# Fourier transforms of an early-fusion kernel: a bank for the second transposes, copies spread over six steps, and V filled by GpSimd

## The chip, the cores and the metric

The kernel is one program on one core of a Trainium2 chip. The metric is the device time in microseconds. TensorE (PE in the rows) multiplies and transposes, VectorE (DVE) and ScalarE (ACT) copy its results out of PSUM, GpSimd (POOL) fills buffers, and SyncE (SP) issues the DMAs. PSUM has 8 banks of 512 floats in each of 128 partitions, and the Fourier part uses them all.

## The reference

A batch of 32 images of 64 x 64 goes through a Fourier neural operator; its output joins 128 text tokens of width 64 and then runs through attention, slice attention, a recurrence and a mixture of experts. Only the operator is touched by the change:

```python
v = h @ p_w + p_b                               # h: image and two grid planes; 32 channels
for i in range(4):
    x_ft = rfft2(v)                             # 12 x 24 modes are kept
    out_ft[:, :, :12, :12]  = einsum('bixy,ioxy->boxy', x_ft[:, :, :12, :12], W1)
    out_ft[:, :, -12:, :12] = einsum('bixy,ioxy->boxy', x_ft[:, :, -12:, :12], W2)
    v = irfft2(out_ft) + einsum('bcxy,cd->bdxy', v, w_w[i]) + w_b[i]
    v = batch_norm(v)                           # relu after it, except in the last layer
```

## The kernel before

All of v lives in the SBUF tensor V: 128 partitions are 4 images x 32 channels, and 8 groups q of 4 images stand beside each other, 4096 points each. The transforms are matrix products with cosine tables. One after the other run: a forward transform of the images alone (`pe_forward` with `first=True`), the lift to 32 channels, and four layers of mixing of the modes (line 401), inverse transform with batch norm statistics (lines 440 to 523), and, after the first three, a forward transform of V (`first=False`, 8 groups).

**The forward transform** is a pipeline in steps t, 8 of them to a group of images; s is the step within a group. The order of the instructions on each engine is the order of the loops below, so an instruction that waits holds up all behind it.

- TensorE in step t: four transposes of a piece of V (`turn`, line 230); the product along y of the piece two steps back (`along_y`, line 241); in steps s = 3, 4, 5 a third each of the second transposes, for the group before (`turn_y1`, line 251); in step s = 7 the product along x (`along_x`, line 258), whose result lies in PSUM banks 5 to 7.
- VectorE: `vb` (line 323) copies each `turn` out of PSUM into one of three buffers; `t1` (line 328) copies each third of `turn_y1`, in its steps s = 4, 5, 6; `xs` (line 288) copies half of the result of `along_x` into XS, 8 copies to a group.
- ScalarE: `ready` (line 297) applies batch norm and relu to a piece of V four steps ahead of `turn`; `y1` (line 303) copies two results of `along_y` into the buffer Y1, at odd steps; `xs` (line 291) copies the other 8 parts of the result.

Banks 0 to 2 hold `turn`, 3 and 4 `along_y`, and 5 to 7 first `turn_y1`, a bank for each third, and then `along_x`. So the first `turn_y1` waits for all 16 XS copies of the group before. The XS copies run in steps s = 0, 1, 2 after their `along_x`, 3, 3 and 2 on each of both engines.

One more wait matters. Y1 holds one group. The `y1` of step s = 3 is the first to write into it for the next group, and it waits until all three `turn_y1` have read it:

```python
if u % 4 == 0 and not first:
    act.wait_ge(s_t1p, (n0 + u // 4) * 3)
```

On TensorE the third `turn_y1` is issued in step s = 5, two steps after; the `along_y` of step s = 6 waits for this `y1`. After the last `turn`, `keep_clock` puts a 512-column product into each step.

**Filling V.** V must hold the images, two grid planes and a row of ones in 5 rows of each 64, and zeros in the others, before the first inverse transform reads it. GpSimd zeroes partitions 32 to 63 and 96 to 127 (line 673), and SyncE's queue loads the rest: the images (2 rows, line 188), the grid (3 rows, line 189) and zeros from DRAM (25 and 2 rows, lines 190 and 191), each for both halves of the partitions; groups 0 to 6 first, and group 7 after the lift, since its place in V holds the lift's tables. TensorE waits for the 16 loads and the 4 fills ahead of the first inverse transform. A barrier of SyncE, TensorE, ScalarE and VectorE stands between the lift and the first mixing; SyncE reaches it when it has issued all loads.

Of the kernel before, what the change touches and what calls it, by code (L numbers as in the profile page):

```python
# [15 lines left out]
P = 128  # L16
# [63 lines left out]
def fourier_operator(nc, barrier, ps, x, y_img, s_yout, d, step0):  # L80
# [68 lines left out]
    def sync_program(sp):  # L149
        n = 0  # L150
        sp.dma_start(V0[0:B, 0, :], x).then_inc(s_x, 16)
        for dst, src in ((ident, d["ident"]), (fy, d["fy"]), (fx, d["fx"])):
            sp.dma_start(dst[:], src).then_inc(s_x, 16)
        sp.wait_ge(s_zero, 4)
        sp.dma_start(V0[B:B + 3, 0, :], d["grid"]).then_inc(s_x, 16)
        for dst, src in ((lifts, d["lifts"]), (ix, d["ix"]), (iy, d["iy"]), (avg4, d["avg4"])):
            sp.dma_start(dst[:] if dst is not lifts else dst, src).then_inc(s_const, 16); n += 1
        for r in range(2):
            t, c = P // 2 * r, slice(P // 2 * r, P // 2 * (r + 1))
            sp.dma_start(lift[t:t + 2, c], d["lift"][2 * r:2 * r + 2, c]).then_inc(s_const, 16)  # L160
            sp.dma_start(lift[t + 2:t + 5, c], d["lift"][QB:QB + 3, c]).then_inc(s_const, 16)
            n += 2

        def layer_weights(l):

            sp.dma_start(W[:].rearrange("p k x c -> p (k x c)"), d["modes"][bass.ds(l, 1)].rearrange("l p n -> (l p) n")).then_inc(s_w, 16)
        def conv_weights(l):
            sp.dma_start(conv[:], d["w_blocks"][bass.ds(l, 1)].rearrange("l c e -> (l c) e")).then_inc(s_lay, 16)
        conv_weights(0)
        sp.wait_ge(s_qzero, 1)  # L170
        for b in range(QB):
            c = slice(C * b, C * (b + 1))
            for k, name in enumerate(("w_b", "bn_g", "bn_b")):
                sp.dma_start(pv[c, k, :], d[name]).then_inc(s_const, 16)
            sp.dma_start(qone[c, b:b + 1], d["q_w"]).then_inc(s_const, 16)
            n += 4
        for h in QUARTERS:
            sp.dma_start(qb[h.start:h.start + QB, 0:1], d["q_b4"]).then_inc(s_const, 16); n += 1
        assert n == NDMA, n
        layer_weights(0)  # L180

        def v_rows(q0, q1):

            n = q1 - q0
            for r in range(2):
                t = P // 2 * r
                rows = x[QB * q0:QB * q1, :].rearrange("(q b) n -> b q n", b=QB)[2 * r:2 * r + 2]
                sp.dma_start(V[t:t + 2, q0:q1, :], rows).then_inc(s_rows, 16)
                sp.dma_start(V[t + 2:t + 5, q0:q1, :], d["grid"].unsqueeze(1).broadcast_to([3, n, XY])).then_inc(s_rows, 16)
                sp.dma_start(V[t + 5:t + 30, q0:q1, :], d["zero"].unsqueeze(1).broadcast_to([25, n, XY])).then_inc(s_rows, 16)  # L190
                sp.dma_start(V[t + 30:t + 32, q0:q1, :], d["zero"][0:2].unsqueeze(1).broadcast_to([2, n, XY])).then_inc(s_rows, 16)
        v_rows(0, NQ - 1)
        sp.wait_ge(s_xr, NQ)
        v_rows(NQ - 1, NQ)
        barrier(sp, step0 + 1)
        for l in range(L - 1):
            sp.wait_ge(s_mix, MIXED * (l + 1))
            layer_weights(l + 1)
            sp.wait_ge(s_sum, NQ * NSUB * (l + 1))
            conv_weights(l + 1)  # L200
        for j in range(NQ // 4):
            for r in range(2):
                sp.wait_ge(s_qv, NSUB // 2 * j + 2 * (r + 1))
                sp.wait_ge(s_qw, NSUB // 2 * j + 2 * (r + 1))
                for g, h in enumerate(QUARTERS):
                    row, part = B // 2 * j + QB * g, slice(XY // 2 * r, XY // 2 * (r + 1))
                    sp.dma_start(y_img[row:row + QB, part], QO[h.start:h.start + QB, j, part]).then_inc(s_yout, 16)
# [13 lines left out]
    def pe_forward(pe, n0, nq, source, first):  # L221
        def turn(t):
            q, s = divmod(t, NSUB)
            if not first:
                pe.wait_ge(s_v, NSUB * (n0 - 1) + t + 1)
            if not first or t >= 3:
                pe.wait_ge(s_vb, NSUB * n0 + t - 2)
            for j in range(4):
                piece = slice(512 * s + P * j, 512 * s + P * (j + 1))
                mm = pe.transpose(ps[:, t % 3, P * j:P * (j + 1)], source[:, q, piece], ident[:])  # L230
            mm.then_inc(s_tr, 1)

        def along_y(t):
            k = t % 2
            pe.wait_ge(s_vb, NSUB * n0 + t + 1)
            if k == 0 and (not first or t >= 4):
                pe.wait_ge(s_y1, NSUB // 2 * n0 + t // 2 - 1)
            for j in range(4):
                c = 48 * (4 * k + j)
                for h in QUARTERS:  # L240
                    mm = pe.matmul(ps[h, 3 + t // 2 % 2, c:c + 48], VB[t % 3][:, j, h], fy[:], start=True, stop=True)  # L241
            mm.then_inc(s_f1, 1)

        def turn_y1(q, g):
            if g == 0:
                pe.wait_ge(s_y1, NSUB // 2 * (n0 + q + 1))
                if not first:
                    pe.wait_ge(s_xa, (n0 + q + NQ - 1) * 8)
                    pe.wait_ge(s_xd, (n0 + q + NQ - 1) * 8)
            for j in range(4):  # L250
                mm = pe.transpose(ps[:, 5 + g, P * j:P * (j + 1)], Y1[:, 4 * g + j, :], ident[:])  # L251
            mm.then_inc(s_t1p, 1)

        def along_x(q):
            pe.wait_ge(s_t1, (n0 + q + 1) * 3)
            for j in range(KY):
                for h in HALVES:
                    mm = pe.matmul(ps[h, 5 + j // 4, 96 * (j % 4):96 * (j % 4) + 96], T1[:, j, h], fx[:], start=True, stop=True)  # L258
            mm.then_inc(s_f2, 1)

        for t in range(NSUB * (nq + 1)):
            q, s = divmod(t - NSUB, NSUB)
            if t < NSUB * nq:
                turn(t)
            if 2 <= t < NSUB * nq + 2:
                along_y(t - 2)
            if q >= 0 and 3 <= s <= 5:
                turn_y1(q, s - 3)
            if t >= NSUB * nq + 2 and not first:
                keep_clock(pe, 0, 1)  # L270
            if q >= 0 and s == 7:
                along_x(q)
        if not first:
            keep_clock(pe, 0, 6)
# [8 lines left out]
    def xs_copy(op, q, b, h, c, bank=5):  # L283
# [3 lines left out]
        dst = XS[r:r + 32].rearrange("p (g k) x s b -> p g k (x s) b", g=3)[:, :, :, :, QB * q + (b ^ 2 * (q % 2))]  # L287
        return op(dst, src)  # L288

    def act_copy(dst, src):  # L290
        return nc.scalar.activation(dst, src, ACT.Copy)  # L291

    def act_forward(act, n0, nq, first):
# [4 lines left out]
        def y1(u):  # L298
            act.wait_ge(s_f1, NSUB * n0 + 2 * u + 2)
            if u % 4 == 0 and not first:  # L300
                act.wait_ge(s_t1p, (n0 + u // 4) * 3)
            src = ps[:, 3 + u % 2, 0:384].rearrange("p (t k m) -> p t k m", t=8, k=KY)
            nc.scalar.activation(y1_view(u % 4), src, ACT.Copy).then_inc(s_y1, 1)
        def xs(q, part):
            act.wait_ge(s_f2, n0 + q + 1)
            for b, h, c in xs_parts()[:8][part]:
                xs_copy(act_copy, q, b, h, c).then_inc(s_xa, 1)
        for t in range(-4, NSUB * (nq + 1) + 3):
# [2 lines left out]
            if t >= 3 and t % 2 == 1 and (t - 3) // 2 < nq * NSUB // 2:  # L311
                y1((t - 3) // 2)
            q, s = divmod(t - 2 * NSUB, NSUB)
            if not first and q >= 0 and s < 3:
                xs(q, slice(3 * s, 3 * s + 3))

    def dve_forward(dve, n0, nq, first):
        def vb(t):
            dve.wait_ge(s_tr, NSUB * n0 + t + 1)

            if t >= 3:
                dve.wait_ge(s_f1, NSUB * n0 + t - 2)
            nc.vector.tensor_copy(VB[t % 3].rearrange("p t n -> p (t n)"), ps[:, t % 3, :]).then_inc(s_vb, 1)  # L323
        def t1(q, g):
            dve.wait_ge(s_t1p, (n0 + q) * 3 + g + 1)
            if g == 0 and q:
                dve.wait_ge(s_f2, n0 + q)
            nc.vector.tensor_copy(T1[:, 4 * g:4 * g + 4, :].rearrange("p k n -> p (k n)"), ps[:, 5 + g, :]).then_inc(s_t1, 1)
        def xs(q, part):
            dve.wait_ge(s_f2, n0 + q + 1)  # L330
            for b, h, c in xs_parts()[8:][part]:
                xs_copy(nc.vector.tensor_copy, q, b, h, c).then_inc(s_xd, 1)
        for t in range(NSUB * (nq + 1) + 3):
# [3 lines left out]
            if 0 <= q < nq and 4 <= s <= 6:  # L337
                t1(q, s - 4)
            q, s = divmod(t - 2 * NSUB, NSUB)
            if not first and q >= 0 and s < 3:  # L340
                xs(q, slice(3 * s, 3 * s + 3))

# [87 lines left out]
    def pe_inverse(pe, m):  # L432
# [47 lines left out]
        pe.wait_ge(s_oa, OCOPIES * (m + 1))  # L480
        pe.wait_ge(s_od, OCOPIES * (m + 1))
        pe.wait_ge(s_lay, 16 * m + 16)
        pe.wait_ge(s_rows, 16 * 16)
        pe.wait_ge(s_vzero, 4)
        for q in range(2):
            turn_o(q); along_x(q, 0); along_x(q, 1)
        for n in range(4):
# [178 lines left out]
    def gpsimd_program(pool):  # L666
        nc.gpsimd.memset(V0[B:2 * B, 0, :], 0.0).then_inc(s_zero, 1)
        pool.wait_ge(s_zero, 4)
        for part in (slice(0, NQ - 1), slice(NQ - 1, NQ)):
            if part.start:  # L670
                pool.wait_ge(s_xr, NQ)
            for rows in (slice(C, 2 * C), slice(3 * C, P)):
                nc.gpsimd.memset(V[rows, part].rearrange("p q n -> p (q n)"), 0.0).then_inc(s_vzero, 1)

    return ctx, dict(sync=sync_program, tensor=tensor_program, scalar=scalar_program, vector=vector_program,
                     gpsimd=gpsimd_program), step0 + 3 * L, own
# [1697 lines left out]
```

## Time and profile before

| | |
|---|---|
| Median of 3 runs | 2646.31 us (2643.15 to 2651.16) |
| Time of the profiled execution | 2643.97 us, its span 2642.1 us |
| TensorE, matmuls | 2032.6 us busy, 77% of the span |
| TensorE, weight loads | 1568.1 us, 59% |
| VectorE | 1558.7 us, 59% |
| ScalarE | 1068.8 us, 40% |
| GpSimd | 138.5 us, 5% |
| Mean granted TensorE clock | 0.861 of full |

The span is what the profiler recorded between the first and the last instruction; the 1.9 us beside it lie around the program. No engine is busy all the time, so the time is set by chains of waits that differ from stage to stage. The Fourier operator takes the first 1,160 us or so of the span.

### The profile page before, as it was taken

To read this page: it belongs to the slowest core of one execution; us is meant where nothing else is said; L and a number is where in the kernel's file an instruction comes from. 1 tells how busy PE (TensorE), PEld (TensorE's weight loads), DVE (VectorE), ACT (ScalarE), POOL (GpSimd) and SP (SyncE) were. 2 spreads that over 40 slices of the span, in tenths; PEclk is the share of its full clock that TensorE was granted. 3 is DMA by queue.
4 is the path that set the end of the run, shared out by engine and by line. 5 is a ranking of instruction groups with operands and counts; after the bars stand their busy time and mean duration, and the time that the engine had idled before them with its cause. 6 is when DMAs were issued, how large, how long until landed. Compare 5 with 4: busy or idle time off the path is not lost. (4 is left out here: it accounts for less than half of the span.)

```text
span 2642.1 us, 63476 instructions
## 1 busy us (share of the span) xinstructions
PE 2032.6 (77%) x28163; PEld 1568.1 (59%) x28163; DVE 1558.7 (59%) x3417; ACT 1068.8 (40%) x1902; POOL 138.5 (5%) x83
## 2 busy tenths in 40 slices
PE   5489778987889877975886677766777777756997
PEld 3366656666665665634665465645666666655775
DVE  7456666666666666645555554454666666664454
ACT  6435665557545765432322323333221222222332
POOL 7100000000000000001000000000000000011000
PEclk8789888998889988997988889888887887775998
DMA  3200001000010000011000000000000000000001
GB/s 132 86 7 3 3 3 37 2 3 2 2 37 2 3 3 2 1 26 43 1 1 1 1 1 1 1 1 1 2 2 2 2 2 2 2 1 1 1 1 24
DMA packets 20796, 29.60 MB, mean 11 GB/s; under 512 B 16773, under 2 KB 18822, under 8 KB 19401
## 3 DMA queue, kind: packets, MB, share of 16 engines
q1 hardware_dynamic: 20524, 25.55, 3.3%
q8 instruction: 223, 3.65, 0.6%
q14 instruction: 49, 0.40, 0.1%
HBM read 23.45 MB, written 2.10 MB: 10 GB/s over the span
## 5 line engine op out<-in xcount | busy, mean ns | idle before, releaser
L575 ACT ACTIVATE fno_V<-ps,fno_wb_col 128x512 f32<-128x512 f32 x256 | 164.3, 687 | 211.1 <-DVE fno_XS L523 211.1
L523 DVE BATCH_NORM_STATS2 fno_XS<-ps 128x6 f32<-128x512 f32 x256 | 165.8, 690 | 132.3 <-PE ps L475 132.3
L323 DVE COPY fno_stage<-ps 128x512 f32<-128x512 f32 x200 | 137.8, 691 | 132.5 <-PE ps L230 127.7
L291 ACT ACTIVATE fno_XS<-ps 32x288 f32<-32x288 f32 x256 | 171.7, 671 | 43.9 <-PE ps L258 35.4
L288 DVE COPY fno_XS<-ps 32x288 f32<-32x288 f32 x256 | 172.0, 672 | 28.0 <-PE ps L258 17.9
L475 PEld LDWEIGHTS ps<-fno_iy,fno_XS 48*128 48x128 f32 x2048 | 124.2, 187 | 104.3 <-issue 104.3
L297 ACT ACTIVATE fno_V<-fno_V,fno_agg 128x512 f32<-128x512 f32 x192 | 148.3, 807 | 4.0 <-DVE fno_agg L559 2.6
L475 PE MATMUL ps<-fno_iy,fno_XS 48*128 48x128 f32 x2048 | 148.7, 285 | 0.0
L472 PE MATMUL ps<-fno_V,fno_conv 64*64 64x512 f32 x1024 | 140.2, 617 | 0.7
L230 PE MATMUL ps<-fno_ident,fno_V 128*128 128x128 f32 x768 | 134.6, 304 | 0.0
L241 PE MATMUL ps<-fno_fy,fno_stage 128*32 128x48 f32 x6400 | 117.3, 219 | 13.4 <-DVE fno_stage L323 7.2
L251 PE MATMUL ps<-fno_ident,fno_stage 128*128 128x128 f32 x300 | 65.4, 358 | 79.8 <-DVE fno_XS L288 66.1
L1493 PEld LDWEIGHTS ps<-weights,moe_ht 128*128 128x128 f32 x768 | 106.8, 195 | 32.6 <-issue 2.3
L241 PEld LDWEIGHTS ps<-fno_fy,fno_stage 128*32 128x32 f32 x6400 | 90.1, 117 | 52.9 <-issue 40.1
L1481 PE MATMUL ps<-moe_XTA,weights 128*128 128x384 f32 x256 | 114.0, 528 | 7.1 <-DVE H L1476 7.1
L1486 ACT ACTIVATE moe_ht<-ps 128x384 f32<-128x384 f32 x128 | 62.9, 491 | 133.5 <-PE ps L1481 133.5
L1141 PE MATMUL ps<-sl_xb,sl_w 128*128 128x130 f32 x384 | 63.4, 344 | 66.3 <-DVE sl_w L1132 66.3
L410 DVE COPY fno_stage<-ps 32x192 f32<-32x192 f32 x192 | 91.2, 475 | 27.3 <-PE ps L401 21.4
L1141 PEld LDWEIGHTS ps<-sl_xb,sl_w 128*128 128x128 f32 x384 | 61.9, 257 | 73.0 <-DVE sl_w L1132 73.0
L230 PEld LDWEIGHTS ps<-fno_ident,fno_V 128*128 128x128 f32 x768 | 96.3, 155 | 11.6 <-issue 1.5
L291 ACT ACTIVATE fno_stage<-ps 32x192 f32<-32x192 f32 (+1 forms) x193 | 93.5, 485 | 22.2 <-PE ps L401 17.6
L1493 PE MATMUL ps<-weights,moe_ht 128*128 128x64 f32 x768 | 102.4, 271 | 0.0
(377 smaller groups left out, 4262.6 us busy)
## 6 DMA issues: line engine op xcount, KB each, us to landing
fno_W<-in_modes SPq DMA_DIRECT2D x4, 2304.0 KB, 9.0
fno_V<-in_zero SPq DMA_DIRECT2D x2, 2800.0 KB
out<-H SPq DMA_DIRECT2D x6, 256.0 KB, 4.7
H<-in_txt SPq DMA_DIRECT2D x4, 256.0 KB, 5.1
fno_V<-in_zero SPq DMA_DIRECT2D x2, 400.0 KB
fno_V<-in_grid SPq DMA_DIRECT2D x2, 336.0 KB
fno_XS<-in_x SPq DMA_DIRECT2D x1, 512.0 KB
fno_V<-in_lifts SPq DMA_DIRECT2D x1, 512.0 KB
```

The costliest lines, as they stand in the source:

```text
L230: mm = pe.transpose(ps[:, t % 3, P * j:P * (j + 1)], source[:, q, piece], ident[:])
L241: mm = pe.matmul(ps[h, 3 + t // 2 % 2, c:c + 48], VB[t % 3][:, j, h], fy[:], start=True, stop=True)
L288: return op(dst, src)
L291: return nc.scalar.activation(dst, src, ACT.Copy)
L297: act.activation(v, v, ACT.Relu, bias=shift, scale=scale).then_inc(s_v, 1)
L323: nc.vector.tensor_copy(VB[t % 3].rearrange("p t n -> p (t n)"), ps[:, t % 3, :]).then_inc(s_vb, 1)
L472: pe.matmul(bank[e][HALVES[r ^ e], :], conv[h, h], V[h, 2 * p + e, 512 * s:512 * (s + 1)], start=True, stop=False, skip_group_check=True)
L475: mm = [pe.matmul(bank[e][:, P * j:P * (j + 1)], G2[64 * e:64 * e + HK, s, j, :], iy[64 * e:64 * e + HK, :], start=False, stop=True, skip_ ...
L523: nc.vector.bn_stats(stats[:, unit(p, s, e), :], ps[:, 4 + 2 * (s % 2) + e, :]).then_inc(s_st, 1)
L575: act.activation(V[:, 2 * p + e, 512 * s:512 * (s + 1)], ps[:, 4 + 2 * (s % 2) + e, :], ACT.Identity, bias=wb_col[:]).then_inc(s_vw, 1)
L1141: mm = pe.matmul(bank(k, hp // 2)[:, q:q + 2 * (D + 1)], w[k][:, c, P * hp:P * (hp + 1)], xb[k][:, c].rearrange("p b e -> p (b e)"), start ...
L1493: mm = pe.matmul(ps[:, 3 * k + c, D * e:D * (e + 1)], ht[e % 2][:, P * c:P * (c + 1)], w2[:, D * e:D * (e + 1)], start=True, stop=True)
```

## The change

The diff, cut to its core:

```diff
@@ sync_program
                 sp.dma_start(V[t + 2:t + 5, q0:q1, :], d["grid"]...)
-                sp.dma_start(V[t + 5:t + 30, q0:q1, :], d["zero"]...).then_inc(s_rows, 16)
-                sp.dma_start(V[t + 30:t + 32, q0:q1, :], d["zero"][0:2]...).then_inc(s_rows, 16)
+        sp.wait_ge(s_vzero, 1)
         v_rows(0, NQ - 1)
-        sp.wait_ge(s_xr, NQ)
+        sp.wait_ge(s_vzero, 2)
         v_rows(NQ - 1, NQ)
@@ pe_forward
         def turn(t):
-            if not first or t >= 3:
-                pe.wait_ge(s_vb, NSUB * n0 + t - 2)
+            if not first or t >= 2:
+                pe.wait_ge(s_vb, NSUB * n0 + t - 1)
-                mm = pe.transpose(ps[:, t % 3, ...
+                mm = pe.transpose(ps[:, t % 2, ...
         def along_y(t):
-                    mm = pe.matmul(ps[h, 3 + t // 2 % 2, ...
+                    mm = pe.matmul(ps[h, 2 + t // 2 % 2, ...
         def turn_y1(q, g):
             if g == 0:
                 pe.wait_ge(s_y1, NSUB // 2 * (n0 + q + 1))
-                if not first:
-                    pe.wait_ge(s_xa, (n0 + q + NQ - 1) * 8)
-                    pe.wait_ge(s_xd, (n0 + q + NQ - 1) * 8)
+            if not first or g:
+                pe.wait_ge(s_t1, 3 * (n0 + q) + g)
-                mm = pe.transpose(ps[:, 5 + g, ...
+                mm = pe.transpose(ps[:, 4, ...
         def along_x(q):
             pe.wait_ge(s_t1, (n0 + q + 1) * 3)
+            if not first:
+                pe.wait_ge(s_xa, (n0 + q + NQ - 1) * 8)
+                pe.wait_ge(s_xd, (n0 + q + NQ - 1) * 8)
@@ xs_share, used by both act_forward and dve_forward for every step
+    def xs_share(q, s, nq):
+        if q == nq - 1:
+            return slice(3 * s, 3 * s + 3) if s < 3 else slice(0, 0)
+        return slice(2 * s, 2 * s + 2) if s < 2 else slice(s + 2, s + 3)
@@ pe_inverse
-        pe.wait_ge(s_rows, 16 * 16)
-        pe.wait_ge(s_vzero, 4)
+        pe.wait_ge(s_rows, 16 * 8)
@@ gpsimd_program
-            for rows in (slice(C, 2 * C), slice(3 * C, P)):
-                nc.gpsimd.memset(V[rows, part]...).then_inc(s_vzero, 1)
+            nc.gpsimd.memset(V[:, part]...).then_inc(s_vzero, 1)
```

In words: `turn` has banks 0 and 1, `along_y` 2 and 3, `turn_y1` bank 4 alone, so each third waits until `t1` has copied the one before; `along_x` keeps 5 to 7 and is now what waits for the XS copies of the group before. These run 2, 2, 1, 1, 1, 1 in steps s = 0 to 5 on each engine, and for the last group 3, 3, 2 as before. The copies of ScalarE in step s = 3 stand behind its `y1` of that step, those of s = 4 and 5 behind it too. GpSimd zeroes all 128 partitions of V in two fills, and SyncE loads 8 pieces after the fills.

## Rows read from the trace of the kernel before

**Rows 1.** Longest waits, 84 to 140 us: who for whom, us in total, times, longest.

```profile
PE ps L440 <- DMA fno_V<-in_zero: 26.9, 1, 26.9
```

**Rows 2.** Instructions in order of time, 83 to 150 us: start, duration, engine, line.

```profile
84.84 1.13 PE L217 MATMUL ps<-fno_stage,fno_ident 128*128 128x512 f32 x2 [1.40 <-SPq L2192]
...
135.77 1.50 PE L440 MATMUL ps<-fno_ident,fno_stage 128*112 128x128 f32 x6 [26.92 <-DMA fno_V<-in_zero]
```

**Rows 3.** The same view, TensorE alone, second layer.

```profile
437.40 0.84 PE L440 MATMUL ps<-fno_ident,fno_stage 128*112 128x128 f32 x6 [3.06 <-ACT fno_stage L291]
438.56 0.94 PE L452 MATMUL ps<-fno_ix,fno_XS 48*128 48x128 f32 x12 [0.32 <-DVE fno_XS L517]
440.56 1.66 PE L452 MATMUL ps<-fno_ix,fno_XS 48*128 48x128 f32 x12 [1.06 <-ACT fno_XS L571]
```

**Rows 4.** The same view, GpSimd alone, 0 to 240 us.

```profile
6.24 48.04 POOL L673 MEMSET fno_V<- 32x28672 f32 x2 [2.01 <-DVE fno_XS L644]
66.78 7.07 POOL L673 MEMSET fno_V<- 32x4096 f32 x2 [12.51 <-PE ps L355]
```

**Rows 5.** Groups of instructions by line, GpSimd: busy us, mean ns of one.

```profile
L1404 POOL MEMSET moe_XTA<- 64x6144 f32 x1 | 5.2, 5212 | 0.2 <-SPq L2197 0.2
```

**Rows 6.** Busy time of each engine in stretches, then granted clock, DMA share, GB/s.

```profile
28.00:66.00 38.00, 23.86 (x43) 11.20 (x42) 36.22 (x52) 36.56 (x53) 26.22 (x2) 0.66 0.32 122
90.00:105.00 15.00, 11.20 (x354) 9.90 (x348) 14.06 (x31) 14.30 (x30) 0.00 (x0) 1.00 0.14 58
...
303.25:309.50 6.25, 5.21 (x80) 4.46 (x80) 3.38 (x6) 1.18 (x2) 0.00 (x0) 0.50 0.01 3
```

**Rows 7.** Longest waits in the first layer's forward transform, 256 to 420 us.

```profile
ACT fno_stage L303 <- PE ps L251: 36.1, 7, 6.3
```

**Rows 8.** TensorE in order of time, same stretch: products along x of four of the groups.

```profile
275.86 2.20 PE L258 MATMUL ps<-fno_fx,fno_stage 128*64 128x96 f32 x48
...
367.98 2.20 PE L258 MATMUL ps<-fno_fx,fno_stage 128*64 128x96 f32 x48
...
385.80 2.20 PE L258 MATMUL ps<-fno_fx,fno_stage 128*64 128x96 f32 x48
...
402.10 2.20 PE L258 MATMUL ps<-fno_fx,fno_stage 128*64 128x96 f32 x48
```

**Rows 9.** Instructions in order of time, 300 to 345 us: one period of the pipeline.

```profile
305.18 1.06 PE L230 MATMUL ps<-fno_ident,fno_V 128*128 128x128 f32 x4
...
306.27 0.69 DVE L323 COPY fno_stage<-ps 128x512 f32<-128x512 f32 x1 [1.40 <-PE ps L230]
...
312.67 2.20 PE L258 MATMUL ps<-fno_fx,fno_stage 128*64 128x96 f32 x48
...
314.80 0.66 PE L230 MATMUL ps<-fno_ident,fno_V 128*128 128x128 f32 x4
...
315.50 0.69 DVE L323 COPY fno_stage<-ps 128x512 f32<-128x512 f32 x1 [2.50 <-PE ps L230]
...
316.22 2.06 DVE L288 COPY fno_XS<-ps 32x288 f32<-32x288 f32 x3
...
318.43 2.00 ACT L291 ACTIVATE fno_XS<-ps 32x288 f32<-32x288 f32 x3
...
320.46 0.81 ACT L297 ACTIVATE fno_V<-fno_V,fno_agg 128x512 f32<-128x512 f32 x1
...
323.27 0.87 PE L251 MATMUL ps<-fno_ident,fno_stage 128*128 128x128 f32 x4 [3.68 <-DVE fno_XS L288]
...
327.79 0.66 PE L251 MATMUL ps<-fno_ident,fno_stage 128*128 128x128 f32 x4
...
328.03 0.68 DVE L328 COPY fno_stage<-ps 128x512 f32<-128x512 f32 x1
...
328.55 0.49 ACT L303 ACTIVATE fno_stage<-ps 128x384 f32<-128x384 f32 x1 [5.11 <-PE ps L251]
...
330.72 2.20 PE L258 MATMUL ps<-fno_fx,fno_stage 128*64 128x96 f32 x48
```

More of the change, by code:

```diff
@@ L189, in v_rows @@
                 sp.dma_start(V[t + 2:t + 5, q0:q1, :], d["grid"].unsqueeze(1).broadcast_to([3, n, XY])).then_inc(s_rows, 16)
-                sp.dma_start(V[t + 5:t + 30, q0:q1, :], d["zero"].unsqueeze(1).broadcast_to([25, n, XY])).then_inc(s_rows, 16)
-                sp.dma_start(V[t + 30:t + 32, q0:q1, :], d["zero"][0:2].unsqueeze(1).broadcast_to([2, n, XY])).then_inc(s_rows, 16)
+        sp.wait_ge(s_vzero, 1)
         v_rows(0, NQ - 1)
-        sp.wait_ge(s_xr, NQ)
+        sp.wait_ge(s_vzero, 2)
         v_rows(NQ - 1, NQ)
@@ L225, in turn @@
                 pe.wait_ge(s_v, NSUB * (n0 - 1) + t + 1)
-            if not first or t >= 3:
-                pe.wait_ge(s_vb, NSUB * n0 + t - 2)
+            if not first or t >= 2:
+                pe.wait_ge(s_vb, NSUB * n0 + t - 1)
             for j in range(4):
                 piece = slice(512 * s + P * j, 512 * s + P * (j + 1))
-                mm = pe.transpose(ps[:, t % 3, P * j:P * (j + 1)], source[:, q, piece], ident[:])
+                mm = pe.transpose(ps[:, t % 2, P * j:P * (j + 1)], source[:, q, piece], ident[:])
             mm.then_inc(s_tr, 1)
@@ L240, in along_y @@
                 for h in QUARTERS:
-                    mm = pe.matmul(ps[h, 3 + t // 2 % 2, c:c + 48], VB[t % 3][:, j, h], fy[:], start=True, stop=True)
+                    mm = pe.matmul(ps[h, 2 + t // 2 % 2, c:c + 48], VB[t % 3][:, j, h], fy[:], start=True, stop=True)
             mm.then_inc(s_f1, 1)
@@ L246, in turn_y1 @@
                 pe.wait_ge(s_y1, NSUB // 2 * (n0 + q + 1))
-                if not first:
-                    pe.wait_ge(s_xa, (n0 + q + NQ - 1) * 8)
-                    pe.wait_ge(s_xd, (n0 + q + NQ - 1) * 8)
+            if not first or g:
+                pe.wait_ge(s_t1, 3 * (n0 + q) + g)
             for j in range(4):
-                mm = pe.transpose(ps[:, 5 + g, P * j:P * (j + 1)], Y1[:, 4 * g + j, :], ident[:])
+                mm = pe.transpose(ps[:, 4, P * j:P * (j + 1)], Y1[:, 4 * g + j, :], ident[:])
             mm.then_inc(s_t1p, 1)
@@ L301, in y1 @@
                 act.wait_ge(s_t1p, (n0 + u // 4) * 3)
-            src = ps[:, 3 + u % 2, 0:384].rearrange("p (t k m) -> p t k m", t=8, k=KY)
+            src = ps[:, 2 + u % 2, 0:384].rearrange("p (t k m) -> p t k m", t=8, k=KY)
             nc.scalar.activation(y1_view(u % 4), src, ACT.Copy).then_inc(s_y1, 1)
         def xs(q, part):
-            act.wait_ge(s_f2, n0 + q + 1)
+            if part.start == 0 and part.stop:
+                act.wait_ge(s_f2, n0 + q + 1)
             for b, h, c in xs_parts()[:8][part]:
@@ L313, in act_forward @@
             q, s = divmod(t - 2 * NSUB, NSUB)
-            if not first and q >= 0 and s < 3:
-                xs(q, slice(3 * s, 3 * s + 3))
+            if not first and q >= 0:
+                xs(q, xs_share(q, s, nq))
     def dve_forward(dve, n0, nq, first):
@@ L322, in vb @@
                 dve.wait_ge(s_f1, NSUB * n0 + t - 2)
-            nc.vector.tensor_copy(VB[t % 3].rearrange("p t n -> p (t n)"), ps[:, t % 3, :]).then_inc(s_vb, 1)
+            nc.vector.tensor_copy(VB[t % 3].rearrange("p t n -> p (t n)"), ps[:, t % 2, :]).then_inc(s_vb, 1)
         def t1(q, g):
@@ L327, in t1 @@
                 dve.wait_ge(s_f2, n0 + q)
-            nc.vector.tensor_copy(T1[:, 4 * g:4 * g + 4, :].rearrange("p k n -> p (k n)"), ps[:, 5 + g, :]).then_inc(s_t1, 1)
+            nc.vector.tensor_copy(T1[:, 4 * g:4 * g + 4, :].rearrange("p k n -> p (k n)"), ps[:, 4, :]).then_inc(s_t1, 1)
         def xs(q, part):
-            dve.wait_ge(s_f2, n0 + q + 1)
+            if part.start == 0 and part.stop:
+                dve.wait_ge(s_f2, n0 + q + 1)
             for b, h, c in xs_parts()[8:][part]:
@@ L339, in dve_forward @@
             q, s = divmod(t - 2 * NSUB, NSUB)
-            if not first and q >= 0 and s < 3:
-                xs(q, slice(3 * s, 3 * s + 3))
+            if not first and q >= 0:
+                xs(q, xs_share(q, s, nq))
     def pe_lift(pe):
@@ L671, in gpsimd_program @@
                 pool.wait_ge(s_xr, NQ)
-            for rows in (slice(C, 2 * C), slice(3 * C, P)):
-                nc.gpsimd.memset(V[rows, part].rearrange("p q n -> p (q n)"), 0.0).then_inc(s_vzero, 1)
+            nc.gpsimd.memset(V[:, part].rearrange("p q n -> p (q n)"), 0.0).then_inc(s_vzero, 1)
     return ctx, dict(sync=sync_program, tensor=tensor_program, scalar=scalar_program, vector=vector_program,
```

## The prediction

> **What bounds the kernel now.** I read the waits by stretch first. Between 84 and 140 us one wait stands out: TensorE's first transposes of the inverse transform wait 26.9 us for a load of zeros into V [rows 1]. In order of time they start at 135.77, so the mixing had ended at 108.85 [rows 2]; in the second layer, where V needs no fill, the same place has a gap of 3.06 us [rows 3].
>
> The forward transforms come next, three of eight groups. I took the product along x as the mark of a group. From group 0 to group 5 the marks stand at 275.86 and 367.98, so a period is 92.12 / 5 = 18.42 us; the sixth takes 17.82, the last 16.30 [rows 8]. Inside a period [rows 9] no engine is full. After the product (312.67) VectorE copies 8 parts of XS and 3 pieces of V; only then, at 323.27, may the first second-transpose start, after 3.68 us of idling. The three take to 327.79, and the next product starts at 330.72. ScalarE meanwhile waits up to 6.3 us in front of `y1` (line 303) for the second transposes, 36.1 us in seven times [rows 7]: that is the Y1 wait at step s = 3.
>
> The clock belongs to it: after the idle stretch TensorE runs at the half level, 0.50 of 2.4 GHz, through 303.25 to 309.50, although it works 5.21 of these 6.25 us [rows 6]. The product along x always stood at the full level: all shown take 2.20 us [rows 8].
>
> **The fill of V.** GpSimd's two fills of 28,672 elements took 48.04 us, 24.0 each [rows 4], and 6144 elements over 64 partitions took 5.21 us, 0.85 ns an element, against 0.84 over 32 [rows 4, 5]: the partitions cost nothing, as far as these rows go. One fill of all 128 then ends at 6.24 + 24.0 = 30.3 us; if it grew with the partitions from 64 on, it would be 54.3. The loads left are 4 of 7 groups: per half, 2 and 3 rows of 7 x 16 KB. In 90 to 105 us the queue moved 58 GB/s with 0.14 of 16 engines, 2.2 of them, so 26 GB/s an engine or 0.63 us for 16 KB [rows 6]. Two engines that carry 7 + 7 pieces of either half need 28 x 0.63 = 18 us, and all in all, spread over no more than two, (28 + 42) / 2 x 0.63 = 22 us: landed at 48 to 53, or at 77 with the slow fill. Group 7's fill starts at 66.78, is 3.5 us long instead of 7.07, and its loads (10 pieces) land before 80. The first inverse transform wants them at 112. That cover is 30 us thick.
>
> The share of 0.14 shows two engines at work. The Trainium skill (DMA: Bandwidth & Descriptors, Rules for kernel authors) says that an outermost dimension below 16 confines a whole DMA to at most that many engines; by it the loads of 2 and 3 rows that stay are the worst shaped of all, and the sum would still be the 18 to 22 us above.
>
> The wait leaves the path: 26.92 - 3.06 = 23.9 us, and the transposes and products behind it get 1.1 us back, since at 437.4 they begin at the full level (0.94 us for 12, later 1.66 at the half level, [rows 3]). Costs ahead of it: in the first forward transform the three second transposes now alternate with their copies. Each of two more rounds costs a copy of 0.68 and 0.7 from transposes to copy (314.80 to 315.50) [rows 9] less the half already there, +1.7 us in all, and the third `turn` waits for its bank (0.7 + 0.69 us, where two turns take 1.0), +0.4. Of these 2.1 us 1.4 is hidden, because TensorE stood 1.40 us at the barrier for SyncE's issues [rows 2], which shrink. Sum: -25.0 + 0.7, -24.3 us.
>
> **A period of the forward transform**, counted from the start of a product along x, with durations of [rows 9], first with the clock at the full level. VectorE gets its first piece of V at 2.83 (315.50 - 312.67). Up to the first `t1` it now has 5 pieces of 0.69, 6 XS copies of 0.69 (2.06 / 3) and the `t1` itself, 0.68: 8.26, so the first third is copied at 11.1. Only then may the second `turn_y1` go. Behind it are queued on TensorE the next `turn` and everything else: 0.5 for the transposes, 0.7 to the copy, 0.69 + 0.68 for `vb` and `t1`, 2.6 us: third `turn_y1` at 13.7. Before it was at 327.79 - 312.67 = 15.1. So 1.4 us is won here.
>
> It is lost again on ScalarE. `y1` of step 3 starts 0.76 us after the third `turn_y1` (327.79, 328.55). Behind it are now queued three XS copies, and between them two `ready` and the next `y1`: 2 x 0.49 + 3 x 0.67 + 2 x 0.81 = 4.6 us. The product along x waits for the last of them. Third `turn_y1` to product: 0.76 + 4.6 + 0.14 = 5.5 us, where it was 330.72 - 327.79 = 2.93. Period: 13.7 + 5.5 = 19.1 us, against 16.5 by the same count of the old order, which really took 18.42 with its stretches at the half level.
>
> Now the clock. TensorE's work in a period is 12 us; the rest lies in two gaps of 2.3 us (in front of the second `turn_y1` and of the product) with short bursts between. The nearest rows: a gap of 3.68 us was followed by the half level in every period; in the lift, gaps of 2 to 4 us kept the mean at 0.66 [rows 6]. And now the gap lies in front of the longest piece, the product. At the half level, 12 matmuls went from 0.94 to 1.66 us with their fixed ends in both [rows 3]; per column it is twice, so I put the product at 2.13 + 1.85, the first `turn` and its copy at 1.09 for 0.70 (305.18 to 306.27) [rows 9], and the two later hand-overs at 0.4 each: +3.0 us if all falls at the half level, a period of 22.1. Bounds 19.1 and 22.1; I take 21.2, as about two thirds of the products should meet the half level. That is +2.8 a period, 13.9 for five.
>
> The sixth period has no `ready` left behind step 3, -1.5: 19.7, +1.9. Group 0 has no XS copies; its second and third `turn_y1` wait for `t1`, +1.0 each, +0.4 for the third `turn`: +2.4. The last group gains, since its second transposes no longer wait for the XS copies (now beside them): from 16.3 to between 11.7 and 13.6, I take 13.1, -3.2. Per layer 13.9 + 1.9 + 2.4 - 3.2 = +15.0; three layers +45.0.
>
> Against the profiled execution: 2643.97 - 24.3 + 45.0 = 2664.7; the median of the runs lies 2.3 above that execution, so 2667 us.
>
> **The rivals.**
>
> Full clock (chance 0.20). The gaps are shorter than the 3.68 us that preceded each fall, so TensorE may stay at the full level. A layer is 5 x (19.1 - 18.42) - 0.3 + 2.4 - 4.6 = +0.9; 2643.97 - 24.3 + 2.7 + 2.3 = 2625: faster. It decides at a period of 19.9 us, where three layers cost what the fill gives.
>
> Half level everywhere (0.12). Against the gaps speaks what the lift shows: 0.66 in the mean with TensorE busy 23.86 of 38 us [rows 6]. 22.1 a period: 18.4 + 2.8 + 2.4 - 2.7 = +20.9 a layer, 2685 us. The Trainium skill (TensorE: Matmul & The Clock Gate, A second HAM failure mode: psum-queue depth-cycling) tells of a kernel whose short idles between groups of matmuls, as it cycled PSUM buffers, made the clock swing between its levels; it speaks against a single bank that is handed back and forth, and by it this is the case. The lift's rows agree with it.
>
> The copies do not end last (0.10). If ScalarE got through its tail while TensorE is still at `turn` and `along_y`, the third `turn_y1` would be followed by the old 2.93 us: period 16.6, -12.5 a layer, 2584 us. Against it: 4.6 us of queued work is more than 2.93, and ScalarE idles before the `y1`, not behind it [rows 7, 9].
>
> The loads still come too late (0.03): the forwards as forecast and the 24 us kept, 2691.
>
> **Numbers.** The forecast has 0.55, its own range 2650 to 2683, with periods from 20.1 to 22. A change within 0.3% (8 us) can't be told from none. Of the forecast 0.05 lies below 2654, where also some of the full-clock case ends up (0.05). So slower 0.50 + 0.12 + 0.03, same 0.10, faster 0.15 + 0.10. The range leaves out the 0.10 at 2584 and the highest few: 2618 to 2687.
>
> **What would show it.** First transposes of the inverse at about 112 us behind a gap of 3 us: fill right. A wait of TensorE at line 258 for ScalarE's XS copies, some 2 us, in groups 1 to 6 of each forward, and at line 251 for `t1`: the chain is right. Period marks 21 us apart and products along x of 3.5 to 4 us: the clock is right. Products of 2.2 us and 19 us apart would be the first rival; 17 apart with no wait at line 258, the third. I am wrong in the mechanism if ScalarE's `y1` of step 3 doesn't wait, or if the wait in front of line 258 names VectorE.

## The result and the profile after

The changed kernel takes 2658.61 us (median of 17 runs, 2649.87 to 2666.18) where the kernel before took 2650.45 (17 runs beside them, 2643.15 to 2660.84). The ratio is 1.0032, with a 95% interval of 1.0018 to 1.0046: slower by 0.3%, some 5 to 12 us. The forecast was slower, 2667 from a base of 2646.3: right in sign and inside its range, 2.5 times too large as a difference (20.7 us for 8.2). As a time it is off by 8.4 us and not by 12.5, because the kernel before came out 4.1 us slower over 17 runs than over the 3 of the forecast; that is luck.

The two profiled executions differ by more than the medians: 2664.72 us with a span of 2662.9, against 2643.97 with 2642.1. They are single executions: two of the 17 runs of before were faster than its profiled one, and one of the 17 of after was slower than its own. So the profiles are read here for places and durations; the size comes from the medians.

| Stretch (us, from the two profiles) | Before | After | Difference |
|---|---|---|---|
| Start to the first mixing | 85.9 | 91.1 | +5.2 |
| First mixing to first inverse transform | 49.9 | 26.0 | -23.9 |
| Mixing, layers 2 to 4 | 77.8 | 77.8 | 0.0 |
| Inverse transforms of layers 1 to 3 | 365.4 | 363.7 | -1.7 |
| Three forward transforms of V | 461.8 | 497.4 | +35.6 |
| Last inverse transform to the end | 1601.3 | 1606.8 | +5.6 |

The last line is code that the change does not touch; in the ten kernels below it took between 1591.9 and 1604.0 us. It is a measure of how far two single executions can lie apart where the code is the same.

**The fill.** In order of time, GpSimd and TensorE up to the first inverse transform (start, duration, engine, line):

```profile
6.25 24.01 POOL L680 MEMSET fno_V<- 128x28672 f32 x1 [2.01 <-DVE fno_XS L652]
...
21.46 0.66 PE L249 MATMUL ps<-fno_ident,fno_stage 128*128 128x128 f32 x4 [0.78 <-DVE fno_stage L336]
...
24.52 4.11 PE L259 MATMUL ps<-fno_fx,fno_stage 128*64 128x96 f32 x48 [0.78 <-DVE fno_stage L336]
...
90.08 1.10 PE L216 MATMUL ps<-fno_stage,fno_ident 128*128 128x512 f32 x2 [0.34 <-PEq L2199]
...
91.11 2.87 PE L410 MATMUL ps<-fno_XS,fno_W 64*32 64x64 f32 x96
...
117.12 0.84 PE L449 MATMUL ps<-fno_ident,fno_stage 128*112 128x128 f32 x6 [3.05 <-ACT fno_stage L298]
```

One fill of 128 partitions took 24.01 us, as much as one of 32 [rows 4]. The last row answers to the one with 26.92 us behind the load of zeros [rows 2]: the wait is 3.05 us now, for ScalarE, the same as in the second layer [rows 3]. But it stands at 117.12, not at 112: the product along x of the first forward transform took 4.11 us, where it took 2.20 before, and the first mixing begins at 91.11. The same two places in the kernel before:

```profile
22.55 2.20 PE L258 MATMUL ps<-fno_fx,fno_stage 128*64 128x96 f32 x48 [1.11 <-DVE fno_stage L328]
...
85.90 2.87 PE L401 MATMUL ps<-fno_XS,fno_W 64*32 64x64 f32 x96
```

**The forward transforms.** The waits of the first one, 240 to 420 us (who for whom, us in total, times, longest):

```profile
ACT fno_stage L310 <- PE ps L249: 46.3, 7, 7.3
...
PE ps L249 <- DVE fno_stage L336: 20.4, 15, 2.2
...
PE ps L259 <- issue: 7.1, 5, 1.4
```

The first answers to ScalarE's 36.1 us in front of `y1` [rows 7]: longer now. The second is new, the second transposes waiting for the copy of the one before, in the place of the waits for XS copies. The third is the wait in front of the product along x (line 259); the view names no releaser for it, so it must be found in order of time. One period, same columns as [rows 9]:

```profile
300.71 2.20 PE L259 MATMUL ps<-fno_fx,fno_stage 128*64 128x96 f32 x48 [1.41 <-issue]
...
303.54 0.69 DVE L331 COPY fno_stage<-ps 128x512 f32<-128x512 f32 x1 [4.30 <-PE ps L229]
...
311.21 0.68 DVE L336 COPY fno_stage<-ps 128x512 f32<-128x512 f32 x1
...
311.94 0.66 PE L249 MATMUL ps<-fno_ident,fno_stage 128*128 128x128 f32 x4 [2.23 <-DVE fno_stage L336]
...
314.42 1.11 PE L249 MATMUL ps<-fno_ident,fno_stage 128*128 128x128 f32 x4 [0.88 <-DVE fno_stage L336]
...
315.63 0.49 ACT L310 ACTIVATE fno_stage<-ps 128x384 f32<-128x384 f32 x1 [6.36 <-PE ps L249]
316.15 0.69 ACT L298 ACTIVATE fno_XS<-ps 32x288 f32<-32x288 f32 x1
...
319.74 0.64 ACT L298 ACTIVATE fno_XS<-ps 32x288 f32<-32x288 f32 x1
...
320.48 3.69 PE L259 MATMUL ps<-fno_fx,fno_stage 128*64 128x96 f32 x48 [1.44 <-issue]
```

Counted from the product at 300.71: VectorE's first piece at 2.83, its first `t1` from 10.5 to 11.2, the second `turn_y1` at 11.23 after a gap of 2.23, the third at 13.71, `y1` of step 3 at 14.92, and ScalarE's last XS copy ends at 319.74 + 0.64 = 320.38, 0.10 ahead of the next product. That is the chain forecast. One place differs by the clock: `y1` starts 1.21 us after the third `turn_y1`, where 0.76 was forecast, since the transposes take 1.11 us for 0.66. Then the clock (busy times of the engines in stretches, the granted clock third from the end):

```profile
300.70:312.00 11.30, 8.25 (x233) 6.66 (x233) 8.12 (x13) 8.39 (x13) 0.00 (x0) 1.00 0.01 3
312.50:320.50 8.00, 5.68 (x115) 4.42 (x113) 4.03 (x7) 4.69 (x8) 0.00 (x0) 0.55 0.01 3
320.50:324.00 3.50, 3.50 (x48) 3.48 (x48) 0.00 (x0) 2.61 (x4) 0.00 (x0) 0.56 0.02 5
```

After the gap the clock is at the half level, 1.2 GHz, and in this period it stays there into the next product, which takes 3.69 us. Of the 24 products of the three forwards 11 took 2.9 us or more (up to 4.11), and 13 took 2.2 or little above. A period was 20.6, 21.1 and 20.6 us in the three layers (five periods each), where it had been 18.4.

### The profile page after: what moved, and what is told of

It reads as the page before. It is cut to its first block and busy times, and to the rows that moved or that the text cites. A ratio compares the mean times of both kernels' runs of the same rounds, so it can differ in the third digit from the quotient of the medians.

```text
span 2662.9 us, 63490 instructions
## 1 busy us (share of the span) xinstructions
PE 2068.1 (78%) x28163; PEld 1595.2 (60%) x28163; DVE 1560.2 (59%) x3417; ACT 1075.5 (40%) x1902; POOL 111.1 (4%) x81
## 5 line engine op out<-in xcount | busy, mean ns | idle before, releaser
L229 PE MATMUL ps<-fno_ident,fno_V 128*128 128x128 f32 x768 | 142.8, 317 | 15.3 <-DVE fno_stage L331 14.8
L240 PE MATMUL ps<-fno_fy,fno_stage 128*32 128x48 f32 x6400 | 125.5, 228 | 0.9 <-ACT fno_stage L310 0.9
L240 PEld LDWEIGHTS ps<-fno_fy,fno_stage 128*32 128x32 f32 x6400 | 96.4, 123 | 41.8 <-issue 40.5
L310 ACT ACTIVATE fno_stage<-ps 128x384 f32<-128x384 f32 x100 | 48.7, 487 | 159.7 <-PE ps L249 138.3
L249 PE MATMUL ps<-fno_ident,fno_stage 128*128 128x128 f32 x300 | 59.2, 329 | 64.3 <-DVE fno_stage L336 62.9
```

The source lines that it names most:

```text
L229: mm = pe.transpose(ps[:, t % 2, P * j:P * (j + 1)], source[:, q, piece], ident[:])
L240: mm = pe.matmul(ps[h, 2 + t // 2 % 2, c:c + 48], VB[t % 3][:, j, h], fy[:], start=True, stop=True)
```

## The experiments

Each kernel was timed beside the kernel before on the same chip; the ratios are to that.

**The fill alone.** The forward transforms of before, the fill of after.

```diff
-                sp.dma_start(V[t + 5:t + 30, ...], d["zero"]...)
-                sp.dma_start(V[t + 30:t + 32, ...], d["zero"][0:2]...)
+        sp.wait_ge(s_vzero, 1)
+            nc.gpsimd.memset(V[:, part]...).then_inc(s_vzero, 1)
```

> The forward transforms of the kernel before, with the new fill of V alone (GpSimd zeroes all of V, no loads of zeros). My theory: the 26.9 us wait at the first inverse transform goes and the 5 us that the changed kernel loses up to the first mixing are not there, since they come from its first forward transform: first mixing at 84 us, first inverse transposes at about 111 to 112 us, the whole kernel 24 to 25 us shorter, a ratio of 0.991 to the kernel before. Rival (the 5 us belong to the fill: GpSimd's write to 128 partitions slows the copies of the lift beside it): first mixing at 88 to 91 us, ratio 0.993. Rival (gain given back later): ratio 1.0.

2628.33 us, ratio 0.9938 (0.9919 to 0.9957). TensorE in order of time:

```profile
85.11 2.87 PE L400 MATMUL ps<-fno_XS,fno_W 64*32 64x64 f32 x96
...
111.09 0.84 PE L439 MATMUL ps<-fno_ident,fno_stage 128*112 128x128 f32 x6 [2.98 <-ACT fno_stage L290]
```

The first mixing is at 85.1 and the inverse transform at 111.1, 24.7 us earlier than before: the 5 us at the start are not the fill's. The median moved by less, 11 to 21 us. In the profile 4.0 us of the gain are missing again in the forward transforms (465.8 for 461.8 us), whose code is the same. That they start at another time against the changes of the clock may be the reason; no run shows it.

**The forward transforms alone.** The change with the old fill.

> The changed forward transforms with the old fill and its loads of zeros. My theory: the three forward transforms of V cost 28 to 36 us together, and the slower lift is hidden behind the loads, so the whole is 28 to 36 us longer, a ratio of 1.011 to 1.013, periods between products along x of 20 to 21 us as in the changed kernel. Rival (the two parts work on each other, the forwards are slow only by where they now fall in time): a ratio below 1.005.

2678.09 us, ratio 1.0125 (1.0104 to 1.0146): +33 us, in the expected 28 to 36. The three forwards take 496.6 us in the profile and the periods are 20.6 to 20.8 us. The profiled execution is the fastest of its five, 14 us below their median; its untouched last stretch took 1591.9 us, 9.4 less than in the kernel before. The two halves of the change add up to 16.7 us with an uncertainty of some 7.5, and the whole shows 5 to 12: the two overlap, so it is not shown that the halves work on each other. The gap in front of the first inverse transform shows how the slower start (first mixing at 91.28) hides behind the old loads:

```profile
131.36 1.50 PE L450 MATMUL ps<-fno_ident,fno_stage 128*112 128x128 f32 x6 [17.08 <-DMA fno_V<-in_zero]
```

It starts 4.4 us earlier than in the kernel before (135.77), so the zeros also came in earlier here; no run shows why.

**ScalarE's copies ahead of its waiting `y1`.** All else as changed.

```diff
@@ act_forward
-                xs(q, xs_share(q, s, nq))
+                xs(q, slice(3 * s, 3 * s + 3) if s < 3 else slice(0, 0))
```

> The changed kernel, but ScalarE makes its XS copies 3, 3, 2 in steps 0 to 2, ahead of the y1 that waits for the second transposes; VectorE's stay spread. My theory (ScalarE's copies behind that y1 hold the product along x): no wait of TensorE at the product for ScalarE, third second-transpose at 13.7 us after the product as now, product 2.9 to 3.5 us behind it, period 16.6 to 17.6 instead of 20.6: about 55 us less than the changed kernel, ratio 0.980 to 0.984 to the kernel before. Rival (the single bank and VectorE's chain set the period): period stays 19.5 to 20.6, ratio 1.000 to 1.003.

2621.93 us, ratio 0.9905 (0.9879 to 0.9930): some 34 us less than the changed kernel by the two ratios, and faster than the kernel before. The wait at the product is gone:

```profile
331.95 2.20 PE L259 MATMUL ps<-fno_fx,fno_stage 128*64 128x96 f32 x48
...
345.64 1.12 PE L249 MATMUL ps<-fno_ident,fno_stage 128*128 128x128 f32 x4 [0.91 <-DVE fno_stage L336]
...
350.18 2.91 PE L259 MATMUL ps<-fno_fx,fno_stage 128*64 128x96 f32 x48
```

The third second-transpose still starts 13.69 us after the product, and the next product stands 4.54 behind it, without idling. It takes 4.54 and not 2.93 since the pieces between run at the half level (1.12 us for what takes 0.66). So the cause in ScalarE's queue holds, and the size was missed: ratio 0.9905, not 0.980 to 0.984, and period 18.7 (five of each layer, the three layers' mean), not 16.6 to 17.6. What was left out is the half level between the third second-transpose and the product, and in part in the product (2.91 us, in every second group). The three forwards take 465.3 us in this profile, no less than the 461.8 of the kernel before: by the profiles, what this kernel has ahead of that one is the fill.

**Both engines' copies early.** 3, 3, 2 on both.

```diff
@@ xs_share
-        if q == nq - 1:
+        if True:
             return slice(3 * s, 3 * s + 3) if s < 3 else slice(0, 0)
```

> The changed kernel, but both engines make their XS copies 3, 3, 2 in steps 0 to 2. My theory: ScalarE no longer holds the product, but VectorE reaches its first copy of a second transpose after 8 instead of 6 XS copies, 1.4 us later: period 18 at full clock, 18.5 to 19.5 with its stretches at the half level; ratio 0.990 to 0.994. Rival (the spread of VectorE's copies is worth nothing): the same as with ScalarE's copies early alone, 0.980 to 0.984.

2659.85 us, ratio 1.0051 (1.0030 to 1.0071). The direction is the expected one, but both ranges were missed (ratio 0.990 to 0.994, period 18.5 to 19.5): the period is 20.07 us, and VectorE's spread is worth 38 us by the two medians, more than I gave it. TensorE in order of time:

```profile
298.12 2.62 PE L259 MATMUL ps<-fno_fx,fno_stage 128*64 128x96 f32 x48
...
305.00 0.63 PE L229 MATMUL ps<-fno_ident,fno_V 128*128 128x128 f32 x4 [1.07 <-DVE fno_stage L331]
...
307.80 0.63 PE L229 MATMUL ps<-fno_ident,fno_V 128*128 128x128 f32 x4 [1.11 <-DVE fno_stage L331]
...
313.52 1.11 PE L249 MATMUL ps<-fno_ident,fno_stage 128*128 128x128 f32 x4 [0.91 <-DVE fno_stage L336]
...
318.06 2.88 PE L259 MATMUL ps<-fno_fx,fno_stage 128*64 128x96 f32 x48
```

The third second-transpose is at 15.4 us, 1.7 later than with the spread copies (1.4 forecast), and from there to the next product it is 4.54 us again, at the half level, for 2.93; the product itself is partly slow. Two banks for `turn` show here: TensorE waits 1.1 us twice for VectorE's copy. With the copies at the same steps as in the kernel before (period 18.4), the new banks cost 1.6 us a period.

**The first forward transform with the old banks.** All else as changed.

```diff
@@ pe_forward, act_forward, dve_forward
-            if not first or g:
+            if not first:
                 pe.wait_ge(s_t1, 3 * (n0 + q) + g)
-                mm = pe.transpose(ps[:, 4, ...
+                mm = pe.transpose(ps[:, 5 + g if first else 4, ...
-   ps[:, t % 2, ...   ps[:, 2 + t // 2 % 2, ...
+   ps[:, t % (3 if first else 2), ...   ps[:, (3 if first else 2) + t // 2 % 2, ...
```

> The changed kernel, but the first forward transform, of the images alone, uses the banks of the kernel before (a bank for each second transpose). My theory (the alternation of second transposes and copies there lowers the clock for the product along x and the lift): product at 22.6 instead of 24.5 us and in 2.2 instead of 4.1 us, first mixing at 84 to 86 us instead of 91.1; 5 to 6 us less than the changed kernel, ratio 1.001. Rival (the lift is slow for another reason): first mixing stays at 90 to 91 us.

2654.11 us, ratio 1.0023 (1.0001 to 1.0046). By the ratios the gain is 2.4 us, where 5 to 6 were expected; either is inside the uncertainty. In the profile it is plain:

```profile
22.22 2.20 PE L259 MATMUL ps<-fno_fx,fno_stage 128*64 128x96 f32 x48 [1.11 <-DVE fno_stage L336]
...
84.24 2.87 PE L410 MATMUL ps<-fno_XS,fno_W 64*32 64x64 f32 x96
```

The product takes 2.20 us instead of 4.11, the first mixing begins at 84.2 instead of 91.1.

**The two together.**

> The changed kernel with ScalarE's XS copies 3, 3, 2 ahead of its waiting y1, and the first forward transform with the banks of before. The two effects should add: 0.9905 from the first alone, 4 to 6 us more from the second: ratio 0.988 to 0.989, period 18.7 us.

2619.18 us, ratio 0.9888 (0.9844 to 0.9932), period 18.7 us: they add, as far as this resolves.

**TensorE kept at work in its gaps**, in two lengths, and for two kernels. Added products of 128 columns go into columns of a bank that hold nothing at that moment, and nothing reads them.

```diff
+        def warm(bank, n):
+            for _ in range(n):
+                pe.matmul(ps[:, bank, 384:512], ident[:], stage[:, 4608:4736], start=True, stop=True)
@@ along_x(q), behind its wait for s_t1
+                warm(4, 12)
@@ ahead of turn_y1, step s = 4, while pieces of V remain
+                    warm(2 + (t - 2) // 2 % 2, 16)
```

On the changed kernel, 16 and 12 products:

> The changed kernel, with TensorE kept at work in its two gaps: 16 products of 128 columns into an unused part of a bank ahead of the second of the second transposes, and 12 ahead of the product along x, in each group; their results are read by nothing. My theory (the clock's fall costs 1.5 of the 20.6 us of a period, the rest is the chain through ScalarE): TensorE stays at the full level, all products along x take 2.2 us, the period is 19.1 to 19.4 us and still ends with ScalarE's copies; some 22 to 27 us less than the changed kernel, ratio 0.993 to 0.996 to the kernel before. Rival (the half level lies beside other work and costs nothing, the added products stand in the way): ratio 1.003 or more.

2680.54 us, ratio 1.0113 (1.0081 to 1.0146): slower, against my expectation. All products along x of the three forwards took 2.2 us, so the clock was kept, but I had sized the filling wrongly: in order of time

```profile
313.00 3.84 PE L245 MATMUL ps<-fno_stage,fno_ident 128*128 128x128 f32 x32
...
316.68 0.60 PE L253 MATMUL ps<-fno_ident,fno_stage 128*128 128x128 f32 x4
```

16 products are 32 passes and take 3.84 us, in a gap of 2.2. This run alone fits the rival as well, so the filling was shortened to 8 and 8:

> The kernel with TensorE kept at work, but with 8 and 8 added products of 128 columns in place of 16 and 12. In the run with 16 a product took 0.24 us, so 16 of them took 3.84 us in a gap of 2.2, and held the second of the second transposes back by 1.4 us: its period of 20.84 us holds that delay. 8 take 1.9 us and fit. My theory (the fall of the clock costs 1.5 us a period, ScalarE's queue the rest): all products along x in 2.2 us, period 19.2 to 19.5, three forwards together 480 to 486 us in the profile where the changed kernel had 497; ratio 0.995 to 0.999. Rival (added products and clock do not matter): period 20 or more.

2644.77 us, ratio 0.9983 (0.9964 to 1.0003). All products along x of the three forwards take 2.2 us, each of the 15 periods is 19.3 or 19.4 us, and the forwards take 482.9 us in the profile: within the expected range on each of these three, and 13 us less than the changed kernel by the ratios. The queue shows by name:

```profile
299.91 2.20 PE L264 MATMUL ps<-fno_fx,fno_stage 128*64 128x96 f32 x48 [0.59 <-ACT fno_XS L305]
...
313.66 0.66 PE L253 MATMUL ps<-fno_ident,fno_stage 128*128 128x128 f32 x4 [0.90 <-DVE fno_stage L343]
...
318.54 0.64 ACT L305 ACTIVATE fno_XS<-ps 32x288 f32<-32x288 f32 x1
...
319.23 2.20 PE L264 MATMUL ps<-fno_fx,fno_stage 128*64 128x96 f32 x48 [0.59 <-ACT fno_XS L305]
```

TensorE's wait at the product is put down to ScalarE's XS copy, and the product stands 5.57 us behind the third second-transpose (5.5 forecast). That is the first rival of the prediction made real, the full clock with ScalarE's queue behind it (forecast 19.1). It does not reach the forecast 2625: with the added products in them group 0 grew from 20.0 to 22.8 us and the last group from 12.1 to 13.7, the periods are 0.2 us longer than forecast, and the first 5 us are lost as before.

On the kernel with ScalarE's copies early and the old first transform, 16 and 5 products ahead of the second and the third of the second transposes:

> The same, and TensorE kept at work with 16 and 5 products of 128 columns, read by nothing, ahead of the second and the third of the second transposes of each group. My theory: third second-transpose 13.7 us after the product, next product 2.9 us behind it, all at the full level: period 16.6 to 17 instead of 18.7, 30 to 38 us less, ratio 0.974 to 0.977. Rival (the period of 18.7 is set by something other than the clock): 18.2 to 18.7, ratio 0.986 to 0.989.

2619.98 us, ratio 0.9887 (0.9853 to 0.9922), period 18.13 us with all products in 2.2 us: too long a filling again (16 products in 3.84 us here too), and the ratio falls into the range of the rival. It missed my range of 0.974 to 0.977, and by this run alone the clock would seem to be worth nothing. With 8 and 3:

> ScalarE's copies ahead of its y1, the first transform with the old banks, and TensorE kept at work with 8 and 3 products instead of 16 and 5. The longer filling held the chain back by 1.4 and 0.3 us a period (18.13 us measured). My theory: period 16.4 to 16.6, three forwards 430 to 436 us, 23 to 28 us less than with the longer filling, ratio 0.978 to 0.981, the fastest of all kernels run. Rival (the half level comes back, since the filling no longer closes the gaps): period 17.5 to 18.7, ratio 0.985 to 0.989.

2582.88 us, ratio 0.9757 (0.9728 to 0.9785), the fastest of all. TensorE in order of time:

```profile
302.94 2.20 PE L263 MATMUL ps<-fno_fx,fno_stage 128*64 128x96 f32 x48
...
311.85 2.05 PE L245 MATMUL ps<-fno_stage,fno_ident 128*128 128x128 f32 x16
...
314.15 0.66 PE L253 MATMUL ps<-fno_ident,fno_stage 128*128 128x128 f32 x4 [0.25 <-DVE fno_stage L344]
...
316.63 0.66 PE L253 MATMUL ps<-fno_ident,fno_stage 128*128 128x128 f32 x4
...
319.56 2.20 PE L263 MATMUL ps<-fno_fx,fno_stage 128*64 128x96 f32 x48
```

The third second-transpose is 13.69 us after the product, the next product 2.93 behind it: 16.6 us, both numbers of the hand count at the full clock. The forwards take 426.4 us (465.4 without the added products, 497.4 in the changed kernel), a little less than I expected, and the granted clock (third from the end) stays at 1.00 through the first of them:

```profile
240.00:390.00 150.00, 135.81 (x3162) 108.30 (x3156) 110.26 (x174) 107.87 (x177) 0.00 (x0) 1.00 0.01 3
```

## Why the prediction was right or wrong

**What bounds the kernel** held: the load of zeros at the first inverse transform, and the chain of a period in the forwards.

**The fill** held: 24.0 us for the fill, the loads no longer waited for, 3.05 us of gap left, -23.9 us there.

**The start failed.** I gave the first forward transform's alternation of transposes and copies +2.1 us, of which 1.4 hidden. The step that missed is this term, +0.7 in the sum: it was +5.2 net. The count of the rounds was right (product at 24.52 for 22.55, +2.0), but I kept TensorE at the full level there, with gaps of 0.78 us between bursts of 0.66 us. It fell, the product took 4.11 us, 1.9 more, and the lift behind it ended later still. The run with the old banks in that transform puts this term at its place. I had weighed the clock for the three large forwards, and not for the small one.

**The period** held in its mechanism: second `turn_y1` at 11.2 (11.1 forecast), third at 13.7 (13.7), the product held by ScalarE's last copy (the run with these copies early shows it, and the run with the gaps filled names it), and the clock's share on top (the runs with the gaps filled: 19.3 us, 19.1 forecast). The size was 0.4 us too large: 20.8 us in the mean of 15 periods, 21.2 forecast. What was mis-sized is the share of the half level, which I had put at two thirds of the products. Of the 15 products that begin these periods 7 were slow (3.46 us or more). A period that began with a slow one took 21.8 us in the mean, one that began with a fast one 19.9, close to the bounds of 22.1 and 19.1; with two thirds of the first kind the mean would be some 21.1. The clock alternates, as the forecast had not seen: a period after a slow product is often one with a fast one. And the `turn` behind the slow product at 320.48 was back at the full level (0.66 us at 324.10), where I had counted 0.4 us for it.

**Groups 0, 6 and 7**: +2.5 us (2.4), +1.8 (1.9), -4.1 (-3.2). The second match is luck: I took the old sixth period as the 17.8 of the first layer, and it was 18.7 in the mean of the three; the new one took 20.5, not 19.7. The last group gained nearly the full-clock value of 4.6. Per layer +11.9 for +15.0, three layers +35.6 for +45.0.

**The sum.** In the profiled executions: -24.3 became -20.4 (start, first gap and inverse transforms), +45.0 became +35.6, and +5.6 came from code that is not touched; 20.8 in all, by chance the 20.7 forecast. The medians say +8.2. Of the 12.5 us between the terms of the forecast and the medians, 5.5 are the terms just named (+9.4 too large in the forwards, 3.9 too favourable ahead of them). The other 7 lie between the two profiled executions and the medians of their kernels. That the untouched last 1,600 us differed by up to 15 us among the kernels, and the unchanged forwards by 4.0 between before and the fill alone, shows that single executions scatter so much. The scatter goes with the clock: in the 42 runs of the kernel before beside the experiments, the fastest four (2634 to 2638 us) had a mean granted clock of 0.862 to 0.865 and the slowest three (2657 to 2658 us) 0.855 to 0.856. The profiled execution of the changed kernel had the lowest clock of its 17 runs, 0.849 where their median is 0.854. That fits the 7 us; what makes the clock lower in one execution than in another is not shown.

**The rivals.** The full clock did not come by itself; with the gaps filled it gave the period that this rival had worked out. The third rival, copies that do not end last, was wrong for this kernel: it needs ScalarE's copies ahead of `y1` and filled gaps. The kernel with both, and with the old banks in the first transform, took 2583 us, where it had 2584. The loads did not come late.

The Trainium skill (TensorE: Matmul & The Clock Gate, A second HAM failure mode: psum-queue depth-cycling) had short idles between groups of products making the clock swing; the traces agree, with gaps of 0.88 to 2.23 us, and products of 2.2 and of 2.9 to 4.1 us side by side. Taken as the extreme case it gave 2685 us, which was too much: over half of the products stayed at the full level.

## What to carry to other kernels

When work is moved behind an instruction that waits, count all of the queue between the end of the wait and the next thing that another engine wants; here 4.6 us of ScalarE's queue ate 1.4 us that the transposes had won. A hand schedule of one period with durations from the trace gave the places of the second transposes to 0.1 us, and what it missed in the period lay in the level of the clock; write it for both levels, and for every small loop with gaps, not only for the large ones. Where short gaps can't be closed by real work, products that nothing reads kept the clock up in either length, but they saved time only when they were shorter than the gap.

## What the runs showed of the hardware

- GpSimd filled 128 partitions x 28,672 floats in 24.01 us, the same time as 32 partitions took.
- TensorE's clock fell behind gaps far below the 3.68 us of the kernel before: in the changed first transform, bursts of 0.66 us with gaps of 0.78 us between them were followed by a product at the half level (4.11 us for 2.20), and with the old banks there it took 2.20.
- Filling gaps of 2.2 and about 1 us with 1.9 and 0.7 us of unread products held the clock at 1.00 through a whole forward transform, and was worth some 35 us by the ratios (0.9888 to 0.9757).
- With the granted clock constant the periods became equal to 0.1 us (19.3 to 19.4 us, 15 times); with it swinging they went from 19.7 to 23.0.
- Code that no edit touched took between 1591.9 and 1606.8 us over twelve kernels, one execution each; in the runs of one kernel the longer executions had the lower mean clock (0.865 to 0.855 over 42 runs of the kernel before).
